# Two feed-forward stages: the routing of the slot tokens moved inside the first two dense blocks, five dense blocks and three routed blocks in place of four and four

## The chip, the cores and the metric

The kernel runs on one core of one Trainium2 chip. The metric is the device time of one execution in microseconds (us), the median of several runs. The core's engines are TensorE (PE; its weight loads are PEld), VectorE (DVE), ScalarE (ACT), GpSimd (POOL) and SyncE (SP), which here only issues transfers. Every engine works off its own instructions in order and waits on semaphores.

## The reference

Eight sequences of 512 tokens, 256 wide, go through a block of three parts: half a mixture-of-experts feed-forward, an attention-like layer with fast weights, and the same feed-forward again.

```python
logits = x @ gate_weight.T                       # 32 experts
probs = softmax(logits)
top_vals, top_idx = top_k(probs, 8)
cum = cumsum(top_vals / sum(top_vals))
num_keep = minimum(sum(cum < 0.8) + 1, 8)        # keep until 0.8 is reached
rw = top_vals * (arange(8) < num_keep); rw = rw / sum(rw)
combine = sum(one_hot(top_idx, 32) * rw[..., None], axis=1)
for each expert:                                 # INTER = 96
    g, u = split(x @ w_gu.T)
    out += (silu(g) * u) @ w_d.T * combine[:, e]
x = x + 0.5 * ffn(layernorm(x)); x = x + attn(layernorm(x)); x = x + 0.5 * ffn(layernorm(x))
```

Only the two feed-forwards are changed. The tolerance is met by splitting each float32 factor in a high and a low bfloat16 part and multiplying hi·hi, hi·lo and lo·hi.

## The kernel before

The 4096 tokens are eight blocks of 512 (four row tiles of 128). A feed-forward treats them in two ways. Four dense blocks (0, 2, 4, 6) go through all 32 experts: 3072 inner features are 24 tiles of 128 (`FT`), and for tile f TensorE multiplies gate and up (`up`, L936, six 512-column matmuls each into g and u), VectorE and ScalarE form h = silu(g)·u·c (`silu` L840, `times_up` L1173, `weigh` L1179), cut it in `h_hi` (ScalarE, `high`, L846) and `h_lo` (VectorE, `low`, L1184), and TensorE adds the down product of tile f-2 (`experts_out`, L972). The factor c comes from a matmul every third tile (`spread`, L956). Four sparse blocks (1, 3, 5, 7) are routed: each row is written into the slots of the experts it keeps, in DRAM (`scatter`, L789, eight indirect transfers of GpSimd per row tile), then pairs of slot tiles go through one expert each (`sparse`: transposes L984, gate and up L1009, down L1035), and the results are fetched (`fetch`, L797) and combined by VectorE (`combine`, L1210).

Each feed-forward is two stages, with all engines meeting between them. `route` (L176) loads the four sparse blocks, normalizes, transposes, and computes logits, choice, ranks and slots of their 16 row tiles. Beside it the down weights are loaded 1024 columns at a time and cut (`d_stage`, L348 and L307), and in the first feed-forward also the gate/up/down weights in 12 stages of 1536 columns (`stage`, L343 and L463), while ScalarE's queue clears the slot rows `xs` (L356). `mixed_ffn` (L568) then runs dense blocks 0 and 1, the pairs, and dense blocks 2 and 3. The scatter runs on GpSimd beside blocks 0 and 1, the fetch and the combining beside blocks 2 and 3. `PAIRS` is 80.

The order of the work is written out by hand: lists by tile number f say what each engine does besides the tile's own work. During a block the next dense block is prepared: moments at f=3, normalize at 8, its transposes at 9 and 11, logits at 14, then softmax, choice and weights to f=22 (the table `at` and the `if f ==` lines of `dense`). A buffer of sg, su, h has two places, h_hi and h_lo three.

## Time and profile before

| | us |
|---|---|
| median of 3 runs | 2523.83 (2522.01 to 2528.25) |
| profiled execution, its own time | 2524.38 |
| its span | 2522.6 |
| stretch of the first feed-forward, routing and dense stage | 3.29 to 836.2 |
| stretch of the second | 1736.8 to 2522.6 |

The profile is of one execution. Busy time of an engine is the time in which an instruction of it ran; idle time is put down to what ended it. A stretch's row gives its length and then each engine's busy time with the number of instructions. The granted clock (PEclk) is TensorE's, as a part of full speed. In the names of the trace the prefixes of the stages are shortened: `ffn1r_` is the first routing stage, `ffn_` both dense stages.

### The profile page before, as it was taken

What the parts mean: (1) busy time and instruction counts of PE and PEld (TensorE: products, weight loads), DVE (VectorE), ACT (ScalarE), POOL (GpSimd) and SP (SyncE); (2) the same over time, 40 slices, a digit from 0 to 9 for tenths busy, and PEclk for the clock granted to TensorE, in tenths of its full rate; (3) what the DMA queues carried; (4) which work ended last, traced back from release to release, by engine and by line L of the source; (5) the groups of instructions that cost most, each with busy time, mean ns of one, the idle gap of its engine ahead of it and who ended that gap; (6) DMA issues with size and microseconds to landing.
All of it is one profiled execution on the core that took longest, in us unless ns stands there. A gap on an engine that the chain in (4) does not pass through costs nothing. (4 is left out here: it accounts for less than half of the span.)

```text
span 2522.6 us, 49484 instructions
## 1 busy us (share of the span) xinstructions
PE 2051.8 (81%) x16906; PEld 1405.9 (56%) x16906; DVE 1616.8 (64%) x3675; ACT 1205.6 (48%) x2094; POOL 901.3 (36%) x760
## 2 busy tenths in 40 slices
PE   3099978889999487489898989746399978889997
PEld 3056656665655254377777777535265656665654
DVE  6566644444787576388888888634666734445887
ACT  3133335554322366388888888622133344553322
POOL 4147630000767344132323232223457610002666
PEclk9689989999999798699999999966599989999998
DMA  7801135554122243511111110042101045553121
GB/s 279 309 22 59 34 112 158 155 159 135 46 61 62 84 170 151 192 40 40 48 40 48 40 48 24 9 173 87 59 28 59 31 146 158 153 158 105 53 67 56
DMA packets 173062, 243.17 MB, mean 96 GB/s; under 512 B 25961, under 2 KB 136567, under 8 KB 170321
## 3 DMA queue, kind: packets, MB, share of 16 engines
q1 hardware_dynamic: 145424, 191.66, 23.8%
q0 software_dynamic: 24576, 28.11, 3.9%
q10 hardware_dynamic: 2880, 20.97, 2.1%
q8 instruction: 116, 1.90, 0.3%
q14 instruction: 66, 0.53, 0.1%
HBM read 145.39 MB, written 134.32 MB: 111 GB/s over the span
## 5 line engine op out<-in xcount | busy, mean ns | idle before, releaser
L797 POOL DMA_INDIRECT ffn_arena<-ys,ffn_route_idx x256 | 276.3, 1079 | 681.2 <-issue 354.1
L1844 ACT ACTIVATE scan_arena<-scan_ps 128x512 bf16<-128x512 f32 (+4 forms) x640 | 329.4, 579 | 78.2 <-PE scan_ps L1915 50.5
L840 ACT ACTIVATE ffn_sg<-ffn_g 128x512 f32<-128x512 f32 x192 | 114.4, 597 | 487.5 <-PE ffn_g L936 487.4
L789 POOL DMA_INDIRECT xs<-ffn_arena,ffn_route_idx x256 | 258.7, 1011 | 82.8 <-issue 82.8
L972 PE MATMUL ffn_out<-w_cut,ffn_h_hi 128*128 128x256 bf16 x1536 | 262.0, 273 | 6.8 <-DVE ffn_h_lo L1184 6.2
L1009 PE MATMUL ffn_u<-w_cut,ffn_arena 128*128 x1920 | 223.5, 251 | 53.5 <-issue 39.7
L936 PE MATMUL ffn_g<-ffn_x_hi,w_cut 128*128 128x512 bf16 x768 | 263.8, 385 | 2.8 <-ACT ffn_sg L840 2.8
L936 PE MATMUL ffn_u<-ffn_x_hi,w_cut 128*128 128x512 bf16 x768 | 261.3, 381 | 0.0
L1221 DVE TENSOR_TENSOR ffn_s_h<-ffn_s_sg,ffn_u 128x192 f32<-128x192 f32 x160 | 56.7, 354 | 316.5 <-ACT ffn_s_sg L875 316.5
L1915 PE MATMUL scan_ps<-scan_arena 128*128 128x128 bf16 x2688 | 238.9, 221 | 13.5 <-ACT scan_arena L1844 9.5
L1173 DVE TENSOR_TENSOR ffn_su<-ffn_sg,ffn_u 128x512 f32<-128x512 f32 x192 | 131.8, 686 | 174.3 <-PE ffn_u L936 166.3
L1915 PEld LDWEIGHTS scan_ps<-scan_arena 128*128 128x128 bf16 x2688 | 181.3, 98 | 70.4 <-ACT scan_arena L1844 24.3
L869 ACT ACTIVATE ffn_arena<-ffn_g 128x1024 bf16<-128x1024 bf16 x160 | 163.4, 1022 | 113.8 <-PE ffn_g L984 113.8
L1009 PEld LDWEIGHTS ffn_u<-w_cut,ffn_arena 128*128 128x128 bf16 x1920 | 136.4, 97 | 135.4 <-issue 112.8
L972 PE MATMUL ffn_out<-w_cut,ffn_h_lo 128*128 128x256 bf16 x768 | 209.4, 273 | 0.0
L972 PEld LDWEIGHTS ffn_out<-w_cut,ffn_h_hi 128*128 128x128 bf16 x1536 | 149.0, 98 | 65.7 <-DVE ffn_h_lo L1184 7.0
L1827 POOL TENSOR_TENSOR scan_arena<-scan_arena 128x256 f32<-128x256 f32 x32 | 23.2, 726 | 378.0 <-ACT scan_arena L1844 378.0
L936 PE MATMUL ffn_g<-ffn_x_lo,w_cut 128*128 128x512 bf16 x384 | 147.7, 385 | 0.0
L936 PE MATMUL ffn_u<-ffn_x_lo,w_cut 128*128 128x512 bf16 x384 | 146.5, 381 | 0.0
L1179 DVE TENSOR_TENSOR ffn_h<-ffn_su,ffn_c 128x512 f32<-128x512 f32 x192 | 130.7, 680 | 10.4 <-PE ffn_c L956 10.2
L1210 DVE SCALAR_TENSOR_TENSOR ffn_y_out<-ffn_arena,ffn_route_weight,ffn_y_out 128x256 f32<-128x256 f32 x256 | 128.8, 503 | 13.2 <-DMA ffn_arena<-ys,ffn_route_idx 5.9
L846 ACT ACTIVATE ffn_h_hi<-ffn_h 128x512 bf16<-128x512 f32 x192 | 119.6, 623 | 36.6 <-DVE ffn_h L1179 36.4
(350 smaller groups left out, 4365.4 us busy)
## 6 DMA issues: line engine op xcount, KB each, us to landing
ffn_arena<-xs SPq DMA_DIRECT2D x160, 256.0 KB, 3.0
ys<-ffn_y_out SPq DMA_DIRECT2D x160, 256.0 KB, 3.2
xs<-ffn_y_out ACTq DMA_DIRECT2D x20, 1024.0 KB, 5.8
cols<-qkv_cols SPq DMA_DIRECT2D x8, 1536.0 KB, 5.3
ffn1r_stage<-ffn_w_dram SPq DMA_DIRECT2D x12, 768.0 KB, 7.4
rows<-qkv_rows SPq DMA_DIRECT2D x8, 1036.0 KB, 8.2
scan_rows<-rows SPq DMA_DIRECT2D x32, 259.0 KB, 2.9
scan_cols<-cols SPq DMA_DIRECT2D x32, 256.0 KB, 2.7
```

Source lines behind the costliest of these rows:

```text
L789: pool.indirect_dma_start(xs, bass.IndirectOffsetOnAxis(ap=s.idx[:, k, j:j + 1], axis=0), s.xrow[:, k, :], None, bounds_check=SLOTS - 1, o ...
L797: pool.indirect_dma_start(back[:, k % 2, j, :], None, ys, bass.IndirectOffsetOnAxis(ap=s.idx[:, k, j:j + 1], axis=0), bounds_check=SLOTS - ...
L846: nc.scalar.activation(h_hi[:, f % 3, :], h[:, f % 2, :], ACT.Copy)\
L869: nc.scalar.activation(s_xT[:, n % 2, :], s_xT_ps[n % 2], ACT.Copy).then_inc(s_xT_done, 1)
L936: ins = nc.tensor.matmul(out[:, :], w(wp, f, a, kk), xp[:, b.j, kk, :], start=(kk == 0 and n == 0), stop=(kk == KK - 1 and n == 2))
L972: ins = nc.tensor.matmul(out_ps[tt // 2][:, tt % 2, :], hp, wp[:, cols], start=(f == 0 and n == 0 and tt % 2 == 0), stop=(f == FT - 1 and ...
L1009: ins = nc.tensor.matmul(s_gu_ps[n % 2][:, tt, :], xp, wp, start=(kk == 0 and m == 0), stop=(kk == KK - 1 and m == 2))
L1173: V.tensor_tensor(su[:, f % 2, :], sg[:, f % 2, :], u_ps[f % 2][:, :], ALU.mult)\
L1179: V.tensor_tensor(h[:, f % 2, :], su[:, f % 2, :], c_ps[:, :], ALU.mult)\
L1210: ins = V.scalar_tensor_tensor(mine, back[:, k % 2, j, :], s.weight[:, k, j:j + 1], mine, ALU.mult, ALU.add)
L1844: return nc.scalar.activation(out, in_, ACT.Copy, scale=scale)
L1915: return nc.tensor.matmul(out, lhsT, rhs, start=start, stop=stop, skip_group_check=check)
```

## The change

Blocks 0, 1, 2, 4, 6 are dense now and 3, 5, 7 are routed, so `HALF` is 3: dense blocks of rank 0, 1 and 2 stand ahead of the slot pairs, 3 and 4 behind them. `RT` falls from 16 to 12 and `PAIRS` from 80 to 64. `route` and the class `Routed` are gone. `mixed_ffn` is the only stage of a feed-forward, and does the routing itself: the sparse blocks are normalized, transposed and given logits during dense block 0 (`SPARSE_AT`), softmax to slots follows in tiles 0 to 8 of dense block 1, with ranks, bases and tables on TensorE at tiles 5, 6 and 7. The weight stages are cut as block 0 needs them: stages 0 and 1 by VectorE, the other ten by GpSimd, one every second tile. The down weights are loaded and cut 512 columns at a time, through one buffer, one piece per tile from tile 10 of block 0 to tile 1 of block 1. The clears, now 32 of 512 KB, are issued by SP between these loads. GpSimd makes `h_lo` of the even tiles of block 0 and of tiles 0, 2, 4 and 6 of block 1. The scatter waits for `idx_ready` and begins in block 1. The residual is written over `x_in`, so the load of a later block waits for the store of an earlier one. The weights of the slots (`weight_of`) are made in block 2.

```diff
--- before.py
+++ after.py
@@ -32,7 +32,7 @@
 
 QKV, RATES = 3 * D, 6
 
-DENSE, SPARSE = (0, 2, 4, 6), (1, 3, 5, 7)
+DENSE, SPARSE = (0, 1, 2, 4, 6), (3, 5, 7)
 HALF = (len(DENSE) + 1) // 2
 RT = len(SPARSE) * TPB
 ROWS = RT * P
@@ -43,10 +43,10 @@
 NOWHERE = float(1 << 20)
 GU_STEP = SPAN * W_TILE
 PLACES = 512
-DOWN_STAGE = 1024
+DOWN_STAGE = 512
 Y_RING = 4
 DOWN_COLS = EXPERTS * D
-ZERO_ROWS = 8
+ZERO_ROWS = 4
 BASE_LR_INV = math.log(math.expm1(0.01))
 UNITS, HEADS, CHUNKS = 4, 4, 8
 NS = (3.4375, -4.78125, 2.03125)
...
+class Prep:
+    def __init__(self, q, j, use, dense=None, sparse=None):
+        self.q, self.j, self.use, self.dense, self.sparse = q, j, use, dense, sparse
...
+        temps = sb("slot_temps", [P, 2 * STAGE + DOWN_STAGE])
+        stage = temps[:, 0:2 * STAGE].rearrange("p (j n) -> p j n", j=2)
+        d_stage = temps[0:INTER, 2 * STAGE:]
...
+        sparse_preps = [Prep(1 + i, 1, i, sparse=i) for i in range(NS_)]
+        dense_preps = [Prep(0, 0, 0, dense=blocks[0]), Prep(1 + NS_, 1, NS_, dense=blocks[1])]
+        for i in range(2, NB):
+            dense_preps.append(Prep(NS_ + i, i % 2, i // 2 + (NS_ if i % 2 else 0), dense=blocks[i]))
...
+        SPARSE_AT = (3, 7, 11)
+        DENSE_AT = (None, 15, 13, 9, 9)
+        DOWN_AT = 10
+
+        def low_on_pool(i, f):
+            return f % 2 == 0 and (i == 0 or (i == 1 and f < 7))
...
+        def down_of(i, f):
+            c = i * FT + f - DOWN_AT
+            return c if 0 <= c < NDOWN else None
...
+            def load_weights(c):
+                if first:
+                    if 2 <= c < 4:
+                        sp.wait_ge(w_cut, c - 1)
+                    elif c >= 4:
+                        sp.wait_ge(w_cut_pool, c - 3)
+                    sp.dma_start(stage[:, c % 2, :], w_dram[:, c * STAGE:(c + 1) * STAGE])\
+                        .then_inc(w_in[c % 2], 16)
+
...
+            def load_down(c):
+                if c >= 1:
+                    sp.wait_ge(d_cut, c)
+                sp.dma_start(d_stage[:, :], down_dram[:, c * DOWN_STAGE:(c + 1) * DOWN_STAGE]).then_inc(d_in, 16)
...
+            def clear(at):
+                if first:
+                    for n in at:
+                        sp.dma_start(xs[n * ZERO_ROWS * P:(n + 1) * ZERO_ROWS * P, :]
+                                     .rearrange("(p r) n -> p (r n)", r=ZERO_ROWS), nought)\
+                            .then_inc(zeroed, 16)
...
+            load_weights(7)
+            load_down(0)
+            load_weights(8)
+            clear(range(12, 18))
+            load_dense(1)
+            load_weights(9)
+            load_down(1)
+            load_down(2)
+            clear(range(18, 24))
+            load_weights(10)
+            load_down(3)
+            load_down(4)
+            clear(range(24, SLOTS // (ZERO_ROWS * P)))
...
+            def low(b, f):
+                pool.wait_ge(h_hi_done, b.tiles + (f + 1))
+                nc.gpsimd.tensor_tensor(h_lo[:, f % 3, :], h[:, f % 2, :], h_hi[:, f % 3, :], ALU.subtract)\
+                    .then_inc(h_lo_pool, 1)
...
+                    if f >= 1 and low_on_pool(i, f - 1):
+                        low(b, f - 1)
+                    if first and i == 0 and f % 2 == 0 and f // 2 + 2 < NSTAGE:
+                        cut_low(f // 2 + 2)
+                    for p, at in zip(sparse_preps, SPARSE_AT):
+                        if i == 0 and f == at + 1:
+                            rest_of_row(p)
+                    if down_of(i, f) is not None:
+                        down_low(down_of(i, f))
...
+            pool.wait_ge(idx_ready, 1)
...
+            def down_high(c):
+                act.wait_ge(d_in, 16 * (c + 1))
+                nc.scalar.activation(s.d_hi[:, c * DOWN_STAGE:(c + 1) * DOWN_STAGE], d_stage[:, :],
+                                     ACT.Copy).then_inc(d_hi_done, 1)
...
+            def rank():
+                pe.wait_ge(combT_ready, 2)
+                pe.wait_ge(consts_in, 16)
+                pe.wait_ge(filled, 1)
+                pe.wait_ge(chosen_ready, 1)
...
+                if first and b.blocks == 0 and f % 2 == 0:
+                    if f < 4:
+                        pe.wait_ge(w_cut, f // 2 + 1)
+                    else:
+                        pe.wait_ge(w_cut_pool, f // 2 - 1)
...
+                pe.wait_ge(d_cut, NDOWN)
+                pe.wait_ge(tab_read, 1)
...
+            ROUTE_AT = {5: rank, 6: bases, 7: table}
...
+                {0: [(route_probabilities,)], 2: [(route_choose,)], 3: [(route_match,)], 5: [(route_tiles,)],
+                 6: [(route_keys,)], 7: [(route_slots,)], 8: [(route_table,)], 9: [(moments, p2)],
...
         ys = nc.dram_tensor("ys", (SLOTS, D), F32, kind="Internal").ap()
         zeroed = nc.alloc_semaphore(name="zeroed")
 
-        def ffn(tag, src, dst, w_dram=None):
-            with ExitStack() as held:
-                s = Routed(lambda n, shape, dt: held.enter_context(nc.sbuf_tensor(f"{tag}_{n}", shape, dt)))
-                run(route, tag, s, src, d["route"], d["down_s"], xs, zeroed, w_dram)
-                run(mixed_ffn, tag, s, d["pick"], src, dst, xs, ys, zeroed)
-
-        ffn("ffn1", d["x"], x1, d["ffn_w"])
+        route_in = (d["pick"], d["route"], d["down_s"])
+        run(mixed_ffn, "ffn1", *route_in, d["x"], x1, xs, ys, zeroed, d["ffn_w"])
         run(qkv, x1, d["w_qkv"], d["b_lr"], by_block(cols), by_block(rows))
         run(scan, cols, rows, d["w"], d["wT"], o)
         run(project, by_block(o), x1, d["w_proj"], d["o_weight"], x2)
-        ffn("ffn2", x2, d["out"])
+        run(mixed_ffn, "ffn2", *route_in, x2, d["out"], xs, ys, zeroed)
 
 
 def kernel(L0_attn_x, L0_attn_w0, L0_attn_w1, L0_attn_w2, L0_attn_W_qkv, L0_attn_W_lr, L0_attn_b_lr,
```

SP's queue. Before, in the first routing stage, `ffn1r_d_stage` are loads of down weights and `ffn1r_stage` of the large weights:

```order
L267 DMA ffn1r_stage<-ffn_w_dram 128x1536
L273 DMA ffn1r_d_stage<-down_s_dram 96x1024
L267 DMA ffn1r_stage<-ffn_w_dram 128x1536
L273 DMA ffn1r_d_stage<-down_s_dram 96x1024
L267 DMA ffn1r_stage<-ffn_w_dram 128x1536 x3
```

Now, in block 0 of the first feed-forward; both kinds go to places of `slot_temps`, and L435 are the clears:

```order
L435 DMA xs<-ffn_arena 128x2048 x6
L398 DMA ffn_x_in<-x_dram 128x1024
L424 DMA ffn_slot_temps<-ffn_w_dram 128x1536
L430 DMA ffn_slot_temps<-down_s_dram 96x512 x2
L435 DMA xs<-ffn_arena 128x2048 x6
L424 DMA ffn_slot_temps<-ffn_w_dram 128x1536
L430 DMA ffn_slot_temps<-down_s_dram 96x512 x2
L435 DMA xs<-ffn_arena 128x2048 x8
L424 DMA ffn_slot_temps<-ffn_w_dram 128x1536
L430 DMA ffn_slot_temps<-down_s_dram 96x512 x9
```

The clears have come in, and each down load (96x512) stands behind six or eight of them or behind a large load.

ScalarE. Before, the last part of the routing stage, with the cuts of both kinds and the clears (L356) on its own queue, and nothing of the dense tiles:

```order
L356 DMA xs<-ffn_y_out 128x4096 x2
L348 ACTIVATE ffn_d_hi<-ffn1r_d_stage 96x1024
L343 ACTIVATE w_cut<-ffn1r_stage 128x1536
L356 DMA xs<-ffn_y_out 128x4096 x2
L348 ACTIVATE ffn_d_hi<-ffn1r_d_stage 96x1024
L343 ACTIVATE w_cut<-ffn1r_stage 128x1536
L356 DMA xs<-ffn_y_out 128x4096 x3
```

Now, three tiles of block 0 (silu into `sg`, the high part `h_hi`, then the cuts):

```order
L661 ACTIVATE ffn_sg<-ffn_g 128x512
L667 ACTIVATE ffn_h_hi<-ffn_h 128x512
L673 ACTIVATE w_cut<-ffn_slot_temps 128x1536
L635 ACTIVATE ffn_xT<-ffn_misc 128x512
L678 ACTIVATE ffn_d_hi<-ffn_slot_temps 96x512
L661 ACTIVATE ffn_sg<-ffn_g 128x512
L667 ACTIVATE ffn_h_hi<-ffn_h 128x512
L678 ACTIVATE ffn_d_hi<-ffn_slot_temps 96x512
L661 ACTIVATE ffn_sg<-ffn_g 128x512
L667 ACTIVATE ffn_h_hi<-ffn_h 128x512
L673 ACTIVATE w_cut<-ffn_slot_temps 128x1536
L678 ACTIVATE ffn_d_hi<-ffn_slot_temps 96x512
```

Each cut of down weights (`ffn_d_hi`) has come between the high part of one tile and the silu of the next.

GpSimd. Before, the start of the dense stage, where the scatter (L789) begins at once:

```order
L778 TENSOR_TENSOR ffn_rstd<-ffn_var_eps,minus_half 128x4
L784 TENSOR_TENSOR ffn_x_lo<-ffn_xT,ffn_x_hi 128x512 x2
L789 DMA xs<-ffn_arena,ffn_route_idx 20480x512 x8
L778 TENSOR_TENSOR ffn_rstd<-ffn_var_eps,minus_half 128x4
L789 DMA xs<-ffn_arena,ffn_route_idx 20480x512 x16
```

Now, tiles 10 to 13 of block 0:

```order
L558 TENSOR_TENSOR w_cut<-ffn_slot_temps,w_cut 128x1536
L564 TENSOR_TENSOR ffn_d_lo<-ffn_slot_temps,ffn_d_hi 96x512
L552 TENSOR_TENSOR ffn_h_lo<-ffn_h,ffn_h_hi 128x512
L564 TENSOR_TENSOR ffn_d_lo<-ffn_slot_temps,ffn_d_hi 96x512
L558 TENSOR_TENSOR w_cut<-ffn_slot_temps,w_cut 128x1536
L547 TENSOR_TENSOR ffn_arena<-ffn_xn,ffn_arena 128x4x256
L564 TENSOR_TENSOR ffn_d_lo<-ffn_slot_temps,ffn_d_hi 96x512
L535 TENSOR_TENSOR ffn_rstd<-ffn_var_eps,minus_half 128x4
L552 TENSOR_TENSOR ffn_h_lo<-ffn_h,ffn_h_hi 128x512
L564 TENSOR_TENSOR ffn_d_lo<-ffn_slot_temps,ffn_d_hi 96x512
```

The low cuts of large weights (L558), of down weights (L564), of rows (L547) and of h (L552) share one queue, and the scatter stands behind all of them.

## Rows read from the trace of the kernel before

**Rows 1.** The page, part 1: busy time, share of the span, instructions.

```profile
PE 2051.8 (81%) x16906; PEld 1405.9 (56%) x16906; DVE 1616.8 (64%) x3675; ACT 1205.6 (48%) x2094; POOL 901.3 (36%) x760
```

**Rows 2.** Stretches of the span: length, busy time per engine, clock, DMA share.

```profile
core 0: us, PE busy (x) PEld busy (x) DVE busy (x) ACT busy (x) POOL busy (x), PEclk, DMA share, GB/s
3.29:111.09 107.80, 25.90 (x133) 23.10 (x133) 67.12 (x175) 35.52 (x34) 40.14 (x18) 0.88 0.85 317
111.09:141.52 30.43, 13.35 (x52) 7.92 (x53) 10.49 (x56) 3.11 (x7) 11.37 (x11) 0.59 0.32 110
141.52:242.66 101.14, 99.62 (x612) 60.24 (x613) 66.26 (x140) 34.71 (x59) 60.52 (x59) 0.98 0.10 32
242.66:336.60 93.94, 93.42 (x589) 57.40 (x587) 63.93 (x136) 31.13 (x54) 63.40 (x62) 1.00 0.14 45
336.60:348.10 11.50, 0.00 (x1) 0.01 (x1) 1.29 (x2) 0.00 (x0) 5.84 (x6) 0.68 0.23 70
...
626.20:819.30 193.10, 189.90 (x1173) 113.88 (x1171) 155.34 (x310) 58.74 (x102) 135.49 (x126) 1.00 0.21 59
...
1736.80:1800.00 63.20, 25.63 (x133) 23.04 (x133) 42.23 (x163) 18.81 (x22) 30.81 (x17) 0.50 0.28 85
1800.00:1825.60 25.60, 12.68 (x53) 7.72 (x53) 10.40 (x56) 3.12 (x7) 11.27 (x11) 0.63 0.19 67
...
2021.70:2033.00 11.30, 0.02 (x1) 0.00 (x0) 1.29 (x2) 0.00 (x0) 5.84 (x6) 0.73 0.21 67
2033.00:2312.80 279.80, 248.05 (x2424) 169.60 (x2425) 126.63 (x321) 137.83 (x242) 1.05 (x1) 0.99 0.51 155
...
2505.70:2522.60 16.90, 0.00 (x0) 0.00 (x0) 9.02 (x18) 0.00 (x0) 5.75 (x6) 0.57 0.19 65
```

**Rows 3.** Timeline of TensorE: start, length, instruction; the c matmuls of second block 0.

```profile
1848.25 0.38 PE L956 MATMUL ffn_c<-ffn_combT,ffn_pick 96*128 96x512 bf16 x1
...
1860.17 0.38 PE L956 MATMUL ffn_c<-ffn_combT,ffn_pick 96*128 96x512 bf16 x1
...
1886.59 0.38 PE L956 MATMUL ffn_c<-ffn_combT,ffn_pick 96*128 96x512 bf16 x1
```

**Rows 4.** One line's instructions, 2030 to 2312: min/median/max ns, first and last start.

```profile
L869 ACT ACTIVATE ffn_arena<-ffn_g x80: 1005/1023/1024, 2034.2 to 2297.8; 128x1024 bf16<-128x1024 bf16 x80
```

**Rows 5.** The page, part 5: busy, mean ns of one, idle before.

```profile
L789 POOL DMA_INDIRECT xs<-ffn_arena,ffn_route_idx x256 | 258.7, 1011 | 82.8 <-issue 82.8
```

**Rows 6.** Timeline of VectorE and of SP's queue at the end.

```profile
2505.74 1.29 DVE L1192 TENSOR_TENSOR ffn_y<-ffn_out,ffn_x_in 128x512 f32<-128x512 f32 x2 [1.58 <-PE ffn_out L972]
...
2518.62 0.43 SPq L711 DMA_DIRECT2D out_dram<-ffn_y  x1
```

**Rows 7.** Groups of TensorE instructions: count, busy, mean ns, idle before.

```profile
L418 PE MATMUL ffn1r_rank_ps<-ffn1r_chosen,ffn1r_ones 128*128 128x480 bf16 (+14 forms) x15 | 3.4, 419 | 0.0
```

**Rows 8.** Timelines of ScalarE and GpSimd: cuts of down weights, x_lo.

```profile
126.18 1.16 POOL L784 TENSOR_TENSOR ffn_x_lo<-ffn_xT,ffn_x_hi 128x512 bf16<-128x512 f32 x1 [3.85 <-ACT ffn_x_hi L826]
...
1778.95 2.22 POOL L307 TENSOR_TENSOR ffn_d_lo<-ffn2r_d_stage,ffn_d_hi 96x1024 bf16<-96x1024 f32 x1 [2.11 <-ACT ffn_d_hi L348]
...
1784.68 1.06 ACT L348 ACTIVATE ffn_d_hi<-ffn2r_d_stage 96x1024 bf16<-96x1024 f32 x1 [3.19 <-DMA ffn2r_d_stage<-down_s_dram]
```

**Rows 9.** Transfers, 0 to 125 us: packets, MB, share; count, KB, us to landing.

```profile
q10 hardware_dynamic: 2880, 20.97, 42.0%
...
ffn1r_stage<-ffn_w_dram SPq DMA_DIRECT2D x12, 768.0 KB, 7.4
...
ffn1r_consts<-route_dram SPq DMA_DIRECT2D x1, 72.5 KB, 10.0
```

**Rows 10.** Timelines of VectorE and GpSimd, first routing stage.

```profile
71.19 1.76 DVE L463 TENSOR_TENSOR w_cut<-ffn1r_stage,w_cut 128x1536 bf16<-128x1536 f32 x1 [1.47 <-ACT w_cut L343]
...
72.11 2.81 POOL L307 TENSOR_TENSOR ffn_d_lo<-ffn1r_d_stage,ffn_d_hi 96x1024 bf16<-96x1024 f32 x1 [8.21 <-ACT ffn_d_hi L348]
...
72.86 2.09 DVE L474 TENSOR_SCALAR ffn1r_tot<-ffn1r_tot 128x16 f32<-128x16 f32 x1
```

975 lines of the change are left out of this document (459 added, 516 removed).

## The prediction

> **What bounds the kernel now.** I read the page first, then the table of stretches, then single lines. TensorE is busy 81% of the span [rows 1]. The table of stretches says where it is not, and for how long [rows 2]. The routing stage of the first feed-forward lasts 107.80 us with TensorE busy 25.90, that of the second 63.20 with 25.63. The prologue of the dense stage takes 30.43 and 25.60. Between the second dense block and the slot pairs lie 11.50 and 11.30 us with no matmul, and behind the last one 16.90 more. Elsewhere TensorE is full: 93.42 of 93.94 in a block, 189.90 of 193.10 in the last two, at a granted clock of 1.00. So inside a block a microsecond of TensorE work costs a microsecond, and outside one an idle microsecond can be had back. I call "tile" one of a block's 24 feature tiles: 11.92 us for three of them, 3.97 each; where the next block's transposes and gating logits fall in, six tiles take 26.42 instead of 23.84, so such a preparation costs TensorE 2.58 [rows 3].
>
> **The dense blocks and slot pairs.** One block per feed-forward changes sides. A full block is 24 tiles of 3.97 and one preparation, 98.0 (the table's 101.14 for the first holds its slow start too). Twice: +196.0. In return 80 pairs become 64. The 80 start 2034.2 to 2297.8, that is 263.6 over 79, 3.34 us a pair [rows 4]; 16 fewer, twice, is -106.8. Net +89.2.
>
> **The routing stage.** Its whole length goes, and the prologue stays. First feed-forward: before, the first c matmul of block 0 stood at 141.52, 138.2 after the stage's start at 3.29 (107.80 and 30.43). Now the stage begins with the dense prologue. I take 25.6 for it (the second one's; the first one's 30.43 had its x load behind the clears), and 1.8 for the cut of a weight stage that VectorE now does between less_max and probabilities (1.76 in [rows 10]): 27.4. Gain 110.8. The second cut lies beside the turn of the combine weights. Second feed-forward: 88.8 before (63.20 and 25.60), 25.6 now, gain 63.2. Together -174.0.
>
> **The scatter gap.** GpSimd needs 1011 ns and 82.8/256 of issue for each indirect transfer, 1.33 us [rows 5]. Ninety-six take 128 us. They start when the slots are known, about tile 8 of block 1, and twice stand behind a preparation that is not ready: about 5 us for the root and 14 for x_lo of block 3. 147 us is 37 tiles, and 40 are left before the pairs. So it just fits, 10 us to spare. What comes next is TensorE's wait for the residual of block 2 (1.29 us of VectorE plus hand-over, 2 us): 11.4 becomes 2, twice, -18.8. If the scatter ended 10 us later than I reckon, each further us would cost one.
>
> **The tail.** Before, the last two of 16 tiles were combined behind the last block: the residual ended at 2507.03 and the last store was issued at 2518.62 [rows 6]. With 12 tiles, three tile-steps each, combining ends at tile 42 of 48. The store then goes out 11.6 us earlier, twice: -23.2.
>
> **Extra work in blocks 0 and 1.** Three preparations of slot blocks at 2.58 are 7.7. Ranks, bases and tables on TensorE: 15 rank matmuls took 3.4 us [rows 7], 11 remain, at a higher clock, plus 20 small ones: 2.2. Twice: +19.8. VectorE has room on average (66.26 us of 101.14 busy in block 0, and half the early h_lo goes to GpSimd). The longest piece put in at once is the match of all 12 tiles at tile 3 of block 1. VectorE's whole routing stage was 42.23 us for 16 tiles in the second feed-forward; I take a ninth of it, 4.7, against 1.3 of room in that tile (63.93 of 93.94) and the 2 to 3 by which h_lo may trail: +1 each, +2. The weights of the slots (eight triples) move to block 2, where they are 12 tiles wide and not 16: nothing.
>
> **The down weights, one buffer now.** This is the step that costs. In tiles 10 to 25 ScalarE waits each tile for a load of 192 KB, cuts it high, GpSimd cuts it low, and only then SP may issue the next. The rows of the old stage give the round [rows 8]: GpSimd ended at 1781.17 and ScalarE started on the next load at 1784.68, 3.5 us for 384 KB; I take 3.0 for 192. ScalarE's cut is half of 1.06, GpSimd's 1.16 (x_lo, the same 512 columns), hand-over I take as 0.1: 4.8 us against the tile's 3.97. ScalarE issues in order, so its silu of the next tile stands behind. Fifteen rounds lose 12 us. Against that stand 5 us by which down_high may slip before TensorE feels it (to the next silu 2.2, from high to the out matmuls 3), and 5 us of preparation matmuls in the same tiles. Left: 2, and 3 more where both exps with their table loads and the probabilities meet GpSimd's operations. Second feed-forward: +5; bounds 0 and 12.
>
> **The same in the first feed-forward.** There the even tiles 10 to 18 also have a weight cut on GpSimd ahead of the down cut, 1.5 times 2.12, 3.2 us; five such rounds lengthen by 2.4, 12. And the 32 clears of xs, 512 KB each, go from ScalarE's queue to SP's, ahead of the down loads. Clears moved 20.97 MB with 42% of 125 us, 400 GB/s [rows 9], so six are 7.9 us and eight 10.5. Three groups stand directly ahead of loads 1, 3 and 5. The row of consts, 72.5 KB, shows what that is: it took 10.0 us to land, issued behind 3.6 MB on the same queue. By the issue order, load 1 then lands 6 us late, 3 lands 5 late, 5 lands 9 late: 20. With 12 for the plain rounds, 44; less 10 as above, and less 6 where the waits for cut and clear coincide: +28. The nearest row on the other side is the stage load, 768 KB in 7.4 us with clears beside it in another queue; alone it would move in 2 at 400 GB/s, so they cost it 5 at most. Bounds 8 (loads don't wait behind clears) and 50 (they all do, and nothing coincides).
> The Trainium skill says in "DMA: Bandwidth & Descriptors", section "Queues, rings and completion order", that an engine takes turns between queue rows and consumes one row in ring order; by it the old clears shared the engines with the loads, and the new ones hold them up whole, which speaks against this edit. The trace agrees with its 10.0 us for consts. By the opposite, the sum would be 20 us less.
>
> **GpSimd beside VectorE.** Sixteen h_lo per feed-forward move to GpSimd, at 1.16 us each. I cost them at nothing: the out matmuls that read them come two tiles behind, 3 us after the high part. That cover is gone when GpSimd is in a cut at the time. And a 16-column operation of VectorE took 2.09 us while GpSimd's cut ran from 72.11 to 74.92 [rows 10]; it ended with it. An h_lo subtract reads two tiles of SBUF, as that cut does.
> The Trainium skill, "SBUF — State Buffer", section "Who interferes with whom", has it that GpSimd and a VectorE operation with two SBUF inputs exclude each other for a whole instruction. By that rule each of some 40 GpSimd cuts in blocks 0 and 1 may hold VectorE for up to 3.2 us; the row agrees. My sum has 3 us for it; were none of it hidden, it would be rival C.
>
> **Sum.** -174.0 + 89.2 - 18.8 - 23.2 + 19.8 + 2 + 5 + 28 = -72.0. The profiled execution took 2524.38 us, span 2522.6; the runs' median is 2523.83, the same within 0.1%. So 2524.4 - 72.0 = 2452.4; I say 2452.
>
> **Rivals.** A, the forecast: 2440 to 2468, chance 0.50.
> B, the clears don't stand in the way, or ScalarE's wait is hidden better: the 28 falls to 8 and the 5 to 0: 2428. For it: TensorE has two g buffers and the h ring three. Against: consts' 10.0 us. 0.22.
> C, GpSimd becomes the engine that is waited for in blocks 0 and 1: 40 cuts with half of 1.2 us uncovered, +24, and the scatter ends 10 us late for it: 2484. For it: the 2.09 us for 16 columns. Against: 2 us of room in every tile. 0.24.
> D, slower than before: the two-engine exclusion at its worst. Each tile of blocks 0 and 1 has a GpSimd operation between high and out; if it lengthens every one of the 96 tiles by 1 us, that is +96, and 2549. It decides from 0.75 us a tile on. Against: VectorE's busy share there. 0.02.
> E, the stage doesn't overlap (the route waits hold TensorE in block 1, so that most of the 63.20 comes back twice): about 2520, within 0.3%. 0.02; the route matmuls wait for results that VectorE has two tiles earlier.
>
> **The numbers.** 0.3% (7.6 us) is about what a measurement of this kernel can tell from no change. Faster 0.96, same 0.015, slower 0.025. The range leaves out D, E and half of C's upper side: 2424 to 2485.
>
> **What would show it.** The first c matmul near 30.7; block 0 of the first feed-forward about 137 us, of the second 115, blocks 1 about 101, block 2 94, 2 us before the pairs, 226 us for them. ScalarE's idle ahead of d_hi released by the down load, long three times in the first feed-forward. If block 0 of the first takes 118, the clears were mis-sized (B); if TensorE waits on GpSimd's h_lo for tens of us, C; if it idles before the pairs, the scatter did not fit. Wrong altogether if the routing's idle time reappears in block 1.

## The result and the profile after: 2463 us, and where the 62 us came from

| | us | against the kernel before |
|---|---|---|
| kernel before, median of 4 runs | 2525.27 (2522.01 to 2528.25) | |
| changed kernel, median of 4 runs | 2462.95 (2462.01 to 2464.34) | 0.9754, 95% interval 0.9737 to 0.9771 |
| changed kernel, profiled execution | 2463.1, span 2461.3 | span 61.3 less |

The change makes the kernel 2.5% faster. The forecast was 2452, its own range 2440 to 2468. The first part of the page of the changed kernel, which answers to [rows 1]:

```profile
PE 2120.0 (86%) x16925; PEld 1428.5 (58%) x17106; DVE 1598.0 (65%) x3643; ACT 1211.6 (49%) x2120; POOL 829.7 (34%) x693
```

TensorE works 68 us more than before in a span 61 us shorter. The table of stretches of the changed kernel shows where; it has the columns of [rows 2]. In order: prologue, block 0, block 1, block 2 and the gap ahead of the pairs of the first feed-forward, then prologue, block 0 and block 1 of the second, then the stages between the two:

```profile
3.32:31.31 27.99, 13.91 (x52) 8.14 (x52) 13.58 (x58) 7.13 (x10) 5.24 (x5) 1.00 0.37 131
31.31:175.87 144.56, 116.46 (x672) 69.77 (x685) 82.72 (x167) 61.78 (x92) 73.62 (x45) 0.92 0.55 196
175.87:282.80 106.93, 101.28 (x631) 61.58 (x642) 70.57 (x209) 34.33 (x59) 62.40 (x61) 0.98 0.13 42
282.80:376.78 93.98, 92.84 (x578) 57.36 (x587) 68.05 (x149) 31.16 (x54) 50.47 (x48) 1.00 0.15 47
376.78:378.53 1.75, 0.00 (x0) 0.03 (x1) 1.28 (x2) 0.00 (x0) 0.00 (x0) 1.00 0.00 0
...
1698.04:1723.67 25.63, 12.71 (x51) 7.80 (x53) 10.33 (x56) 4.39 (x8) 5.20 (x5) 0.62 0.15 51
1723.67:1836.45 112.78, 108.59 (x672) 67.92 (x685) 67.95 (x167) 48.62 (x82) 42.36 (x35) 0.97 0.13 40
1836.45:1944.27 107.82, 101.60 (x630) 61.51 (x641) 70.08 (x209) 34.45 (x59) 62.47 (x61) 0.98 0.13 41
...
799.50:1698.00 898.50, 703.73 (x6880) 539.60 (x6944) 642.05 (x1371) 620.13 (x1112) 263.91 (x177) 0.92 0.23 79
```

The routing stages (107.80 and 63.20 us in [rows 2]) are gone, the prologues are 28.0 and 25.6, and the 11.50 us without a matmul ahead of the pairs are 1.75. The stretch that stands out is block 0 of the first feed-forward: 144.56 us with TensorE busy 116.46, where the same block of the second takes 112.78.

**A ruler for the blocks.** The c matmul comes every third tile, so the distance from one to the next is a clock for three tiles. I measure a block from its second c matmul to the second of the next. In the kernel before this is 98.16 in both feed-forwards. With three more preparations at 2.58 a block 0 without any stall would take 105.9, and a block 1 with 2.2 of rank work 100.4. (Two pieces of that length were never reached, though: 17.35 for tiles 21 to 24 was 18.2 at best in the runs here, and 6.7 for the way to tile 3 of block 1 was 8.2.) The changed kernel:

| tiles | 3-6 | 6-9 | 9-12 | 12-15 | 15-18 | 18-21 | 21-24 | to tile 3 of block 1 | sum |
|---|---|---|---|---|---|---|---|---|---|
| block 0 without a stall | 14.5 | 12.8 | 14.1 | 14.1 | 14.5 | 11.9 | 17.35 | 6.7 | 105.9 |
| second feed-forward | 14.5 | 12.8 | 14.1 | 14.2 | 14.5 | 12.0 | 19.0 | 9.8 | 110.9 |
| first feed-forward | 14.5 | 14.0 | 16.3 | 24.5 | 28.1 | 13.6 | 19.1 | 11.3 | 141.5 |

Twenty-four of the 35.6 us that are too many in the first feed-forward lie in tiles 12 to 18. ScalarE's timeline there, in order of time (start, length, instruction, idle before it and what ended that):

```profile
95.15 0.63 ACT L678 ACTIVATE ffn_d_hi<-ffn_slot_temps 96x512 bf16<-96x512 f32 x1 [6.20 <-DMA ffn_slot_temps<-down_s_dram]
...
111.94 0.63 ACT L678 ACTIVATE ffn_d_hi<-ffn_slot_temps 96x512 bf16<-96x512 f32 x1 [10.62 <-DMA ffn_slot_temps<-down_s_dram]
...
131.14 0.63 ACT L678 ACTIVATE ffn_d_hi<-ffn_slot_temps 96x512 bf16<-96x512 f32 x1 [13.05 <-DMA ffn_slot_temps<-down_s_dram]
...
178.88 0.63 ACT L678 ACTIVATE ffn_d_hi<-ffn_slot_temps 96x512 bf16<-96x512 f32 x1 [8.44 <-DMA ffn_slot_temps<-down_s_dram]
...
1838.99 0.63 ACT L678 ACTIVATE ffn_d_hi<-ffn_slot_temps 96x512 bf16<-96x512 f32 x1 [7.82 <-DMA ffn_slot_temps<-down_s_dram]
```

The first three are loads 1, 3 and 5, as forecast. (The sixteen down loads of a feed-forward are numbered 0 to 15.) The fourth and fifth, load 14 of either feed-forward, I had not seen coming. SP's queue shows what stands ahead of each. First around loads 3 and 5, then around load 14 of the second feed-forward (L435 are clears, L424 large weights, L430 down weights, L415 the store of the residual, L398 the load of a block's x):

```profile
97.41 5.74 SPq L435 DMA_DIRECT2D xs<-ffn_arena  x6
103.19 1.20 SPq L424 DMA_DIRECT2D ffn_slot_temps<-ffn_w_dram  x1
104.56 9.59 SPq L430 DMA_DIRECT2D ffn_slot_temps<-down_s_dram  x2
114.20 8.04 SPq L435 DMA_DIRECT2D xs<-ffn_arena  x8
122.28 1.22 SPq L424 DMA_DIRECT2D ffn_slot_temps<-ffn_w_dram  x1
123.54 1.41 SPq L430 DMA_DIRECT2D ffn_slot_temps<-down_s_dram  x1
...
1835.38 0.36 SPq L415 DMA_DIRECT2D out_dram<-ffn_x_in  x1
1835.80 0.42 SPq L430 DMA_DIRECT2D ffn_slot_temps<-down_s_dram  x1
```

Each of loads 3 and 5 stands behind six or eight clears and one large load. Load 14 stands behind a store that waits for the residual of block 0. ScalarE had asked for it at 1831.17, 4.6 us before it was issued.

### The profile page after: what moved, and what is told of

The parts are those of the page before. It is cut to its first block and busy times, and to the rows that moved or that the text cites. A ratio compares the mean times of both kernels' runs of the same rounds, so it can differ in the third digit from the quotient of the medians.

```text
span 2461.3 us, 48592 instructions
## 1 busy us (share of the span) xinstructions
PE 2120.0 (86%) x16925; PEld 1428.5 (58%) x17106; DVE 1598.0 (65%) x3643; ACT 1211.6 (49%) x2120; POOL 829.7 (34%) x693
## 5 line engine op out<-in xcount | busy, mean ns | idle before, releaser
L577 POOL DMA_INDIRECT ffn_arena<-ys,ffn_r_idx x192 | 205.5, 1071 | 570.5 <-DMA ys<-ffn_slot_temps 479.3
L866 PE MATMUL ffn_out<-w_cut,ffn_h_hi 128*128 128x256 bf16 x1920 | 330.9, 275 | 27.0 <-POOL ffn_h_lo L552 13.3
L825 PE MATMUL ffn_u<-ffn_x_hi,w_cut 128*128 128x512 bf16 x952 | 327.1, 385 | 0.7
L825 PE MATMUL ffn_g<-ffn_x_hi,w_cut 128*128 128x512 bf16 x879 | 305.4, 386 | 6.0 <-issue 2.4
L866 PE MATMUL ffn_out<-w_cut,ffn_h_lo 128*128 128x256 bf16 x960 | 263.8, 275 | 0.0
L1935 PE MATMUL scan_ps<-scan_arena 128*128 128x128 bf16 x2688 | 239.0, 221 | 17.6 <-ACT scan_arena L1864 9.5
L866 PEld LDWEIGHTS ffn_out<-w_cut,ffn_h_hi 128*128 128x128 bf16 x1920 | 186.6, 98 | 104.0 <-issue 16.3
L569 POOL DMA_INDIRECT xs<-ffn_arena,ffn_r_idx x192 | 197.1, 1026 | 64.2 <-issue 56.9
L903 PE MATMUL ffn_u<-w_cut,ffn_arena 128*128 x1536 | 178.0, 250 | 40.9 <-issue 29.6
L1220 DVE TENSOR_TENSOR ffn_slot_temps<-ffn_slot_temps,ffn_u 128x192 f32<-128x192 f32 x128 | 45.3, 354 | 234.0 <-ACT ffn_slot_temps L724 234.0
L1172 DVE TENSOR_TENSOR ffn_h<-ffn_su,ffn_c 128x512 f32<-128x512 f32 x240 | 163.4, 681 | 16.6 <-PE ffn_c L850 13.2
L825 PEld LDWEIGHTS ffn_u<-ffn_x_hi,w_cut 128*128 128x128 bf16 x960 | 95.0, 99 | 117.0 <-issue 6.3
L1178 DVE TENSOR_TENSOR ffn_h_lo<-ffn_h,ffn_h_hi 128x512 bf16<-128x512 f32 x208 | 148.0, 712 | 9.4 <-ACT ffn_h_hi L667 8.7
```

Of the source, the lines that this page charges most:

```text
L569: pool.indirect_dma_start(xs, bass.IndirectOffsetOnAxis(ap=s.idx[:, k, j:j + 1], axis=0), s.xrow[:, k, :], None, bounds_check=SLOTS - 1, o ...
L577: pool.indirect_dma_start(back[:, k % 2, j, :], None, ys, bass.IndirectOffsetOnAxis(ap=s.idx[:, k, j:j + 1], axis=0), bounds_check=SLOTS - ...
L825: ins = nc.tensor.matmul(out[:, :], w(wp, f, a, kk), xp[:, b.j, kk, :], start=(kk == 0 and n == 0), stop=(kk == KK - 1 and n == 2))
L866: ins = nc.tensor.matmul(out_ps[tt // 2][:, tt % 2, :], hp, wp[:, cols], start=(f == 0 and n == 0 and tt % 2 == 0), stop=(f == FT - 1 and ...
L903: ins = nc.tensor.matmul(s_gu_ps[n % 2][:, tt, :], xp, wp, start=(kk == 0 and m == 0), stop=(kk == KK - 1 and m == 2))
L1172: V.tensor_tensor(h[:, f % 2, :], su[:, f % 2, :], c_ps[:, :], ALU.mult)\
```

## The experiments

All edits are of the changed kernel; times are compared with its 2463 us, block 0 and block 1 by the ruler above.

How small a difference means something? The ratio to the kernel before has an interval of 0.17% to either side, 4 us, so a gain below that is not shown by the time of the whole alone. The ruler reads one profiled execution. The second feed-forward has the same code in the changed kernel and in the first two experiments, and there its block 0 took 110.9, 110.8 and 112.0, its block 1 104.7, 104.7 and 102.3. Most of this scatter is TensorE's granted clock. Here are tiles 9 to 12 of the first feed-forward with the clears behind, and then with the down loads first. In both TensorE waits 2.0 us for the same normalize, and the rest of the difference is busy time at a granted clock of 0.91 and of 1.00, where part of the stretch was at 1.2 GHz and not at 2.4:

```profile
75.52:93.54 18.02, 15.97 (x95) 9.65 (x94) 10.59 (x14) 5.68 (x9) 9.83 (x7) 0.91 0.35 119
...
74.31:90.63 16.32, 14.28 (x94) 9.25 (x93) 10.60 (x14) 7.24 (x13) 10.81 (x8) 1.00 0.32 99
```

So 1.7 us in three tiles can come and go with the clock, and a block's difference of 2 us or less says little by itself. The waits read line by line, and edits that add up or fail to, carry the argument.

### Clears behind the down loads, and clears in another queue

```diff
-            clear(range(12, 18))
             load_dense(1)
...
-            clear(range(18, 24))
...
-            clear(range(24, SLOTS // (ZERO_ROWS * P)))
...
             load_down(NDOWN - 1)
+            clear(range(12, SLOTS // (ZERO_ROWS * P)))
```

> The changed kernel with the last 20 clears of xs (the three groups that stood ahead of down loads 1, 3 and 5) issued on SP's queue behind the last down load; nothing else differs. Distances here are between the second c matmuls of two blocks: 141.5 us for block 0 of the first feed-forward in the changed kernel, 105.9 would be a block with three preparations and no stall. Theory 1 (loads wait behind clears on the same queue): the three long idles of ScalarE ahead of the down cuts, 6.2, 10.6 and 13.1 us, shrink to 1 to 2 each, block 0 falls by 20 to 26 to about 118, and the whole time to about 2440. Rival 2 (the clears matter only as bandwidth, the stall is the round load, cut high, cut low, load): block 0 stays above 135 and the time within 5 us of 2463. Rival 3 (the scatter now waits for the late clears): block 0 falls as in theory 1, but the gap ahead of the pairs grows above the 2.4 us it has now.

Measured: 2450.4 us, 12.5 less; block 0 fell by 14.3, to 127.2, and the pairs still begin 1.8 us after VectorE starts on the last residual, as before this edit, so the scatter did not wait for the late clears. ScalarE's waits for loads 1, 3 and 5:

```profile
95.09 0.63 ACT L676 ACTIVATE ffn_d_hi<-ffn_slot_temps 96x512 bf16<-96x512 f32 x1 [4.81 <-DMA ffn_slot_temps<-down_s_dram]
...
106.92 0.63 ACT L676 ACTIVATE ffn_d_hi<-ffn_slot_temps 96x512 bf16<-96x512 f32 x1 [5.86 <-DMA ffn_slot_temps<-down_s_dram]
...
118.27 0.63 ACT L676 ACTIVATE ffn_d_hi<-ffn_slot_temps 96x512 bf16<-96x512 f32 x1 [5.48 <-DMA ffn_slot_temps<-down_s_dram]
```

They shrank from 6.2, 10.6 and 13.1, but not to 1 or 2. So the clears were a cause, of 14 us and not of 20 to 26, and something else holds those same loads up by 5 us each.

The other queue, with two clears per tile on ScalarE:

```diff
                     if i == 0:
+                        if f < 16:
...
+                            clear(range(2 * f, 2 * f + 2))
                         if f % 2 == 0 and f // 2 + 2 < NSTAGE:
```

> The changed kernel with all 32 clears issued on ScalarE's queue, two per tile in tiles 0 to 15 of block 0 of the first feed-forward, and none on SP's. The same bytes move beside the same loads, in another queue. Theory 1 (order within a queue): the down loads no longer stand behind clears, block 0 falls from 141.5 to about 122 (ScalarE spends some 0.8 us per tile to issue two, of which little is on TensorE's path), time about 2444. Rival 2 (shared bandwidth holds the loads up whatever the queue): the loads during clears land as late as before, block 0 above 135, time 2458 to 2470.

Measured: 2454.5, block 0 133.4; the three waits are 6.0, 6.8 and 7.3 us. Clears beside the loads, but not ahead of them in their queue, give back 8 of the 14 us. I put that down to order within the queue; the other 6 are the clears' share of the transfer engines and of ScalarE's time, which this pair doesn't part. Nor is the 8 clean: the clears also come evenly now, eight of them from 97 to 122 us where the changed kernel issues 14, and no run kept the bunches and changed the queue alone. The Trainium skill, "DMA: Bandwidth & Descriptors", section "Queues, rings and completion order", has it that an engine serves the queues in turn and one queue in its order; the two runs agree, 8.1 us.

### The down loads ahead of the large ones

```diff
-            load_dense(1)
-            load_weights(9)
             load_down(1)
+            load_dense(1)
+            load_weights(9)
             load_down(2)
-            load_weights(10)
             load_down(3)
+            load_weights(10)
             load_down(4)
+            load_down(5)
             load_weights(11)
```

> The changed kernel with the last 20 clears behind the down loads, as in an earlier run, and down loads 1, 3 and 5 issued directly ahead of the weight loads 9, 10 and 11 (768 KB each) in place of directly behind them. One buffer. Theory 1 (with the clears gone from there, ScalarE still idles 8.0, and in the run with two buffers 6.8, 6.2 and 6.7 us ahead of the cuts of loads 1, 3 and 5; they stand in the queue behind a weight load and, for load 1, behind the 512 KB of the next block's x): the three idles fall to 2 or 3 us, and block 0 of the first feed-forward, second c matmul to second c matmul, from 127.2 to about 116; time about 2440. Rival 2 (GpSimd, which has a weight cut of 3.1 us ahead of the down cut in those same tiles, is the cause, and the loads only show it): block 0 above 123, time 2446 to 2451.

(The 8.0 us named there belong to load 14; with the clears behind, load 1 was waited for 4.81.) Measured: 2445.8, block 0 121.0, another 6.3 us less, between the two forecasts. The cuts of loads 1, 3 and 5 are these:

```profile
88.97 0.62 ACT L677 ACTIVATE ffn_d_hi<-ffn_slot_temps 96x512 bf16<-96x512 f32 x1
...
101.00 0.63 ACT L677 ACTIVATE ffn_d_hi<-ffn_slot_temps 96x512 bf16<-96x512 f32 x1 [4.34 <-DMA ffn_slot_temps<-down_s_dram]
...
111.01 0.63 ACT L677 ACTIVATE ffn_d_hi<-ffn_slot_temps 96x512 bf16<-96x512 f32 x1 [4.10 <-DMA ffn_slot_temps<-down_s_dram]
```

Load 1 is not waited for any more. Loads 3 and 5 still are, 4.3 and 4.1 us after 5.9 and 5.5: they follow loads 2 and 4 now, which stand behind the large loads, and with one buffer each is issued only when the one before has been cut. Over loads 1 to 5 ScalarE waits 11.4 us in place of 18.2, and tiles 12 to 15 are down to 14.06 us, no stall at all. Theory 1 holds in part: the order mattered, but two of the three waits did not go. Block 0 did not come to 116, because tiles 15 to 18 still take 19.7. Of the 6.3 us, 1.7 are the clock in tiles 9 to 12 (the two rows above). And load 1 has also got ahead of the 512 KB of the next block's x, so the rest belongs to that load and the large ones together.

### Two buffers for the down weights

```diff
-        d_stage = temps[0:INTER, 2 * STAGE:]
+        d_stage = temps[0:INTER, 2 * STAGE:].rearrange("p (j n) -> p j n", j=2)
...
-                if c >= 1:
-                    sp.wait_ge(d_cut, c)
+                if c >= 2:
+                    sp.wait_ge(d_cut, c - 1)
```

> The changed kernel with two buffers for the down weights in place of one, in both feed-forwards, the order of all issues unchanged. Theory 1 (the round of one buffer costs TensorE 5 us in block 0 of the second feed-forward and about 12 in the first, the clears the rest): block 0 of the second falls from 110.9 to about 106.5, of the first from 141.5 to about 128; time about 2446. Rival 2 (GpSimd, which makes low cuts of everything in order, is what is waited for, and the buffer only shows it): both stay within 2 us, time 2460 to 2464. Rival 3 (the clears hold up the loads wholly, so that a second buffer helps only where there are none): second falls by 4, first by less than 4; time about 2455.

Measured: 2452.3. Block 0 of the first feed-forward 133.2, of the second 110.4 (0.5 less), both blocks 1 1.9 less. So the round of one buffer costs next to nothing where no other transfer stands in the queue: there ScalarE's cuts of down weights come every 4.2 to 4.3 us where load follows load, and not every 4.8. In the first feed-forward the second buffer gives the loads a head start over the clears. The run with both edits tells this apart:

> The changed kernel with the last 20 clears behind the last down load and two buffers for the down weights: the edits of two earlier runs together (they gave block 0 of the first feed-forward 127.2 and 133.2 us in place of 141.5, and 12.5 and 10.6 us of the whole). Theory 1 (two separate causes: order behind the clears, and the round of one buffer): they add up, block 0 about 119, time about 2440. Rival 2 (a second buffer only gave a load a head start over the clears, the same cause cured twice): block 0 no lower than 125, time 2446 to 2449. Rival 3 (with both gone GpSimd's cuts are the round): block 0 about 122, TensorE's waits for GpSimd's h_lo above the 10 us of the run with the clears behind.

Measured: 2448.0, block 0 126.8, against 127.2 with the clears behind alone. Rival 2: the same cause cured twice. The blocks 1 took 104.7 and 100.4 here, with the same two buffers, so their 1.9 us less of the run before is within the scatter.

### Load 14 and the store

```diff
-            store(0)
             load_down(NDOWN - 2)
-            load_dense(2)
+            store(0)
             load_down(NDOWN - 1)
+            load_dense(2)
```

> The changed kernel with the store of block 0's residual issued behind the down load of piece 14 on SP's queue, where it stood ahead of it (and the load of the next dense block behind piece 15). Theory 1: the store waits for the residual of block 0, so the load behind it lands 8 us after ScalarE has come to its cut at tile 0 of block 1 (idle 8.44 us in the first feed-forward and 7.82 in the second, silu of the next tile behind it), and this, not the match at tile 3, begins the waits of block 1. Then that idle falls to 2 to 3 us, the distance from the first to the second c matmul of block 1 falls from 11.3 and 9.8 us to 7 or 8, and the time by 4 to 10 us, to 2453 to 2459. Rival 2: TensorE waits in block 1 for VectorE, which has the route's probabilities (2.65 us) and the residual (1.29) there; then under 1 us each, and 2461 to 2464.

Measured: 2460.4, 2.5 less. ScalarE's wait for load 14 fell from 7.82 to 2.58:

```profile
1834.17 0.63 ACT L678 ACTIVATE ffn_d_hi<-ffn_slot_temps 96x512 bf16<-96x512 f32 x1 [2.58 <-DMA ffn_slot_temps<-down_s_dram]
```

The way from the first to the second c matmul of block 1 fell to 8.2 in both (11.3 and 9.8). But in the first feed-forward tiles 3 to 6 of block 1 then took 17.8 where they had taken 15.4. About 1.5 of these 2.4 us are TensorE's busy time at a granted clock of 0.90 in place of 1.00; the rest is a longer wait for VectorE's h_lo (2.7 us after 1.8). In the second it was the other way round: 16.4 after 17.8, with a wait of 2.7 us for h_lo in both. So the wait for load 14 was real and cost 3.1 and 1.6 us on the way to tile 3; the wait for VectorE behind it is another one.

### The match in two parts, and h_lo on VectorE alone

```diff
-                {0: [(route_probabilities,)], 2: [(route_choose,)], 3: [(route_match,)], 5: [(route_tiles,)],
+                {0: [(route_probabilities,)], 2: [(route_choose,)], 3: [(route_wanted,)], 4: [(route_match,)], 5: [(route_tiles,)],
...
```

> The changed kernel with the match of the slot tokens split over two tiles of block 1: six of the 12 match steps at tile 3, six at tile 4 with the choice, the scaling at tile 10. Theory 1 (the 4.94 us of VectorE put in at once at tile 3 are what makes TensorE wait 5.0 and 5.4 us for h_lo in the two blocks 1): each block 1 falls by 3 to 5, from 102.3 and 104.7; time 2454 to 2458. Rival 2 (the waits come from VectorE's total work in tiles 0 to 4, or from the down loads at tiles 0 and 1): it falls by less than 1 each, or TensorE waits for the choice at its rank matmuls instead; time 2461 to 2466.

Measured: 2462.3, blocks 1 0.2 and 0.9 less, both within the scatter; TensorE waited 1.6 us for the choice at its rank matmuls, in place of 1.8 and 2.7 for h_lo. Rival 2. Split in this way, the 4.94 us of the match only move the wait.

```diff
         def low_on_pool(i, f):
-            return f % 2 == 0 and (i == 0 or (i == 1 and f < 7))
+            return False
```

> The changed kernel with every h_lo made by VectorE, none by GpSimd. Theory 1 (GpSimd, with its cuts of weights, down weights and rows in the same queue, makes TensorE wait 6.9 us for h_lo in block 0 of the first feed-forward, 0.6 in the second and 3 in each block 1): these go, and since a cut of down weights no longer stands behind an h_lo of 1.16 us, the round shortens too: 3 to 10 us less, 2453 to 2460. Rival 2 (half the early h_lo went to GpSimd because VectorE is full there): 12 more subtracts of 0.69 in block 0 and 4 in block 1 come on the path where VectorE has the route's work: 3 to 10 us more, 2466 to 2473. Rival 3, neither: within 3 us.

Measured: 2459.8, 3.2 less. In block 0 of the first feed-forward TensorE's waits for GpSimd's h_lo (6.9 us) are gone, and waits for h from VectorE have grown from 3.3 to 7.1: 1.8 less in all. Block 1 of the second feed-forward got 2.9 shorter. The ratio's interval overlaps that of the changed kernel, so this run alone says only that giving half the early h_lo to GpSimd bought nothing.

### All together, and what is left in tiles 15 to 18

> The changed kernel with four edits: the last 20 clears behind the down loads, two buffers for the down weights, the store of block 0's residual behind the last two down loads, the match of the slot tokens split over two tiles. If each takes away its own wait: 12.5 + 10.6 + 4 to 8 + 1 less than 2463, which is 2431 to 2435. If they overlap, because TensorE is then held by GpSimd's cuts and h_lo in block 0 and by VectorE in block 1: 2437 to 2442.

Measured: 2443.9, worse than either line of the forecast. The single gains (12.5, 10.6, 2.5, 0.6) don't add up, because two of them are the same. With the new order of the loads:

> The changed kernel with everything that has helped: clears behind, two buffers for the down weights, down loads ahead of the weight loads of the same tile, the store of block 0 behind the last down load, the match split over two tiles. Against 2443.9 of the run with four edits it has only the order of down loads and weight loads changed. Theory 1 (order in SP's queue is what was left): block 0 of the first feed-forward from 122.4 to 110 to 114, time 2433 to 2437. Rival 2 (GpSimd's cuts): above 119, time 2440 to 2444.

Measured: 2439.2, block 0 119.8, which is rival 2 by the block and between the two by the time; ScalarE no longer waits for a down load in it (0.13 us at most). What is left are 19.1 us in tiles 15 to 18 and 18.0 in tiles 9 to 12. In both TensorE waits for VectorE's normalize (2.7 and 2.0 us), of block 1 and of a routed block, and in both the granted clock of the stretch is 0.91, which is 1.7 us more of busy time than the same tiles take at 1.00 in the next run. The changed kernel already shows the slow normalize. VectorE's timeline has four normalizes in block 0 of the first feed-forward, and below them two of the second feed-forward:

```profile
41.03 4.14 DVE L1024 TENSOR_SCALAR ffn_xn<-ffn_x_in,ffn_mean_var,ffn_rstd 128x256 f32<-128x256 f32 x4
62.26 4.45 DVE L1024 TENSOR_SCALAR ffn_xn<-ffn_x_in,ffn_mean_var,ffn_rstd 128x256 f32<-128x256 f32 x4
82.09 5.29 DVE L1024 TENSOR_SCALAR ffn_xn<-ffn_x_in,ffn_mean_var,ffn_rstd 128x256 f32<-128x256 f32 x4
114.89 5.83 DVE L1024 TENSOR_SCALAR ffn_xn<-ffn_x_in,ffn_mean_var,ffn_rstd 128x256 f32<-128x256 f32 x4
...
1732.80 1.38 DVE L1024 TENSOR_SCALAR ffn_xn<-ffn_x_in,ffn_mean_var,ffn_rstd 128x256 f32<-128x256 f32 x4
1751.96 1.38 DVE L1024 TENSOR_SCALAR ffn_xn<-ffn_x_in,ffn_mean_var,ffn_rstd 128x256 f32<-128x256 f32 x4
```

Beside the second of them GpSimd's timeline has this:

```profile
61.66 3.10 POOL L558 TENSOR_TENSOR w_cut<-ffn_slot_temps,w_cut 128x1536 bf16<-128x1536 f32 x1 [2.65 <-ACT w_cut L673]
64.72 1.20 POOL L552 TENSOR_TENSOR ffn_h_lo<-ffn_h,ffn_h_hi 128x512 bf16<-128x512 f32 x1
```

The same instructions take 1.38 us in the second feed-forward, where GpSimd has no large weights to cut, and 4.1 to 5.8 in the first. The second normalize was held until the cut ended at 64.76 and again until the h_lo ended at 65.92, and ran to 66.71. Two more runs ask which engine to relieve.

> The same with every h_lo on VectorE. On the changed kernel that edit gave 3.2 us. If GpSimd is the engine that TensorE waits for once the loads are out of the way: 3 to 6 us less than the kernel without this edit. If VectorE now decides, since it has no idle time left that a load gave it: 2 to 6 us more.

Measured: 2431.6 us, ratio to the kernel before 0.9628 (0.9612 to 0.9644): 31 us less than the changed kernel, 7.5 less than without this edit. (I call it the best kernel below.) More than the 3 to 6 us forecast. Block 0 is 4.1 shorter, 115.8, and not because of waits for GpSimd's h_lo, of which the kernel without this edit had none left there: the normalizes still take 3.6 to 5.3 us, but TensorE waits 1.2 and 1.8 us for them in place of 2.0 and 2.7, and its clock stays at 1.00, which makes 1.7 us in each of the two stretches. The wait for GpSimd's h_lo that did go (2.4 us) stood in the first three tiles, which are 2.7 shorter. Both blocks 1 are at 100.4, the length without a stall (1.7 less each); block 0 of the second feed-forward is 2.3 longer.

```diff
-                    if first and i == 0 and f % 2 == 0 and f // 2 + 2 < NSTAGE:
-                        cut_low(f // 2 + 2)
...
+                    if i == 0 and f % 2 == 1 and f // 2 + 2 < NSTAGE:
+                        cut_low(f // 2 + 2)
```

The removed lines are GpSimd's, the added ones VectorE's.

> The kernel with clears behind, two buffers, down loads ahead of weight loads, late store and split match (2439.2 us, h_lo of even tiles still on GpSimd), with the ten low cuts of large weights on VectorE, at the odd tiles of block 0, instead of on GpSimd. Theory 1 (VectorE and GpSimd hold each other up: in the first feed-forward the four-part normalize takes 4.2, 4.5, 5.3 and 6.1 us on VectorE where GpSimd is in a weight cut of 3.1 us and what follows it, and 1.4 in the second, where there is none; TensorE's transposes wait for it): the normalizes fall to 1.4 to 2.5 us, and although VectorE gets ten cuts of 1.76 us, block 0 of the first feed-forward, second c matmul to second c matmul, falls from 119.8 to 109 to 114, time 2428 to 2434. Rival 2 (work is what counts, and VectorE gets 17.6 us more): block 0 at 120 or more, time 2439 to 2447.

Measured: 2434.4 us, ratio 0.9626 (0.9613 to 0.9639), the same as the last one. The normalizes are 2.21, 2.21, 1.37 and 2.18 us, and tiles 15 to 18 take 14.50, no stall: theory 1 for the normalize. VectorE has 17.6 us of work more, and block 0 is 1.8 shorter all the same, the first three tiles 2.7 shorter; block 1 is 1.7 longer. Block 0 came to 118.05, not to 114 or less: tiles 9 to 12 take 18.8, after 18.0. There TensorE's wait of 2.83 us at 80.06 is for GpSimd's h_lo, and its clock is at 0.91 (busy 15.8 us in place of 14.1 to 14.3). The two ways to part the engines were not combined.

| first feed-forward, block 0 | 3-6 | 6-9 | 9-12 | 12-15 | 15-18 | 18-21 | 21-24 | to 3 | sum |
|---|---|---|---|---|---|---|---|---|---|
| clears on ScalarE's queue | 14.5 | 14.2 | 18.4 | 19.4 | 21.3 | 15.3 | 19.0 | 11.2 | 133.4 |
| clears behind | 14.5 | 14.0 | 18.0 | 18.7 | 16.6 | 15.2 | 19.1 | 11.2 | 127.2 |
| and down loads first | 14.5 | 14.0 | 16.3 | 14.1 | 19.7 | 13.2 | 19.0 | 10.2 | 121.0 |
| and two buffers, store late, match split | 14.5 | 14.0 | 18.0 | 14.1 | 19.1 | 12.8 | 19.2 | 8.2 | 119.8 |
| and all h_lo on VectorE | 15.7 | 13.2 | 15.5 | 14.1 | 16.5 | 12.7 | 19.0 | 9.1 | 115.8 |
| or weight cuts on VectorE instead | 15.1 | 13.8 | 18.8 | 14.1 | 14.5 | 14.4 | 19.2 | 8.2 | 118.1 |

## Why the prediction was right, and where it was not

| term | forecast | measured |
|---|---|---|
| routing stages go | -174.0 | -173.4 |
| two dense blocks more | +196.0 | +196.3 |
| 32 pairs fewer | -106.8 | -112.1 |
| gap ahead of the pairs | -18.8 | -19.4 |
| tail | -23.2 | -23.2 |
| six preparations, ranks | +19.8 | +19.9 |
| match in blocks 1 | +2 | +6.3 |
| first three tiles of blocks 0 | 0 | +5.7 |
| down weights, second feed-forward | +5 | +5.0 |
| down weights and clears, first feed-forward | +28 | +35.6 |
| stages between | 0 | -2.0 |
| sum | -72.0 | -61.3 |

The forecast number lay inside its range, but 11 us below the measured one, and these 11 us have their places in the table. By the stretches it had named, block 0 came to 144.6 and 112.8 us for about 137 and 115, blocks 1 to 106.9 and 107.8 for 101, block 2 to 94.0 for 94, and the pairs to 222.7 for 226.

The terms that come straight from rows held. The prologues are 27.99 and 25.63 for 27.4 and 25.6. The gap and the tail came as the residual and the last store said. The ranks cost 2.2 a block, as the blocks 1 of the best kernel show (100.39 in both, against 98.16). The scatter fitted with room to spare: its last transfer began at 360.21, 16.6 us before the residual of block 2, where I had reckoned 10.

**The pairs.** The mean of [rows 4], 3.34 us, was the wrong price. By the starts of the same copies in the kernel before, the first eight pairs take 22.4 us and each further eight 27.2, so a pair that is left out saves 3.40 and not the mean of all; the measured difference is 3.5 a pair, as the first eight are shorter now too (21.0). The pairs of the second feed-forward now:

```profile
L718 ACT ACTIVATE ffn_arena<-ffn_g x64: 1004/1023/1024, 2040.6 to 2248.1; 128x1024 bf16<-128x1024 bf16 x64
```

**Down weights and clears, first feed-forward.** The mechanism was right, and the place: three long waits of ScalarE, for loads 1, 3 and 5, behind clears. Rivals B, D and E fall. The parts of the 28 were not right. The clears ahead of the loads were put at 20; taking them away gave 14.3. The plain rounds and the even rounds were put at 12 each, less 16; a plain round takes 4.2 to 4.3 us and not 4.8, and the second feed-forward and the two buffers show that it costs next to nothing. What was missing are the large loads of 768 KB (and the 512 KB of x) on the same queue, 6.3 us with 1.7 of the clock in it: I counted their cut on GpSimd and not their transfer ahead of the small load. Missing too is the normalize held up by GpSimd, and the clock. In tiles 12 to 15 TensorE was idle for 8.6 us (the 24.51 less its busy 15.93), and in tiles 15 to 18 for 8.7, never more than 4.6 at a time; ScalarE's idles of 10.6 and 13.1 stand behind them. TensorE's clock then fell to the lower of its two levels, 1.2 GHz, for part of tiles 15 to 18: the granted clock there was 0.76, and TensorE was busy 19.43 us.

```profile
90.52:115.03 24.51, 15.93 (x93) 9.69 (x93) 8.70 (x21) 8.12 (x12) 10.70 (x8) 0.93 0.58 214
115.03:143.17 28.14, 19.43 (x96) 11.09 (x99) 10.82 (x13) 9.64 (x17) 13.86 (x9) 0.76 0.56 204
```

With the clears behind, tiles 15 to 18 have the granted clock of 1.00 and 14.72 us of busy time, so 4.7 of the 14.3 us of that run are the clock's and not the waits' own:

```profile
112.21:128.80 16.59, 14.72 (x99) 9.68 (x97) 8.63 (x12) 7.14 (x13) 10.95 (x8) 1.00 0.27 84
```

**Down weights, second feed-forward.** The 5 us were right by luck. In tiles 3 to 21, which hold eleven of the sixteen loads, the block lost 0.2 us, so the round, 4.2 to 4.3 us and not 4.8, was hidden there. The 5 us are 1.7 in tiles 21 to 24, where TensorE waits 1.44 for VectorE's combine weights, and 3.1 on the way to tile 3 of block 1. Of these, 1.6 went when load 14 no longer stood behind the store; the other 1.5 stayed. I had read the issue order of the first feed-forward and not asked, of the store in the same list, what it waits for.

**The match.** Put at 1 us a block; blocks 1 lost 1.9 and 4.3 beyond the ranks, 1.5 of the 4.3 at a granted clock of 0.90. The piece was sized well (4.94 us for 4.7), but not alone: VectorE comes to it late from the probabilities at tile 0 and the load that ScalarE waits for. That lateness is argued, not shown: splitting the match gave 0.2 and 0.9, and two buffers 1.9 in each in one run and nothing steady in the next. Only the run with every h_lo on VectorE, late store, two buffers and split match brought both blocks to 100.4.

**The first three tiles.** In block 0 they lost 4.7 and 1.0 us; I had costed them at nothing. In the first feed-forward a weight cut of 3.10 and a root of 1.01 stand on GpSimd ahead of the first h_lo, and TensorE waits 2.6 us for it. With all h_lo on VectorE they fell by 2.7 and 1.0.

**GpSimd beside VectorE.** I took 3 us and left the rest to rival C. C as I wrote it (24 us, and the scatter late) did not come. But TensorE waits for GpSimd's h_lo in block 0 and at the head of block 1, which these rows of waits show (total, times, longest), with the waits for the normalize:

```profile
PE ffn_out L866 <- POOL ffn_h_lo L552: 10.0, 4, 3.3
PE ffn_misc L769 <- DVE ffn_xn L1024: 6.9, 3, 3.9
```

**Stages between.** They are untouched. From the last down product of the first feed-forward to the first c matmul of the second, the runs here have 929 to 934 us, so the 2 us say nothing.

## What to carry to other kernels

A queue of transfers is a list in order: before a small load is put on it, name what stands ahead, its bytes and also what its issue waits for. Here clears cost block 0 14 us, large loads 6, and a store that waits for a result 3 on the way into block 1. A second buffer gave a head start, 8 of the 14 us, and next to nothing more (0.4) once the clears were out of the way. And work given to a second engine to relieve the first is only worth it if the two can run at the same time; here half of h_lo on GpSimd bought nothing, and taking it back, once the loads were out of the way, gave 7.5 us. Short idles cost twice: where TensorE's clock fell after them, the work behind took longer too, 4.7 us in one stretch.

## What the runs showed of the hardware

A four-part normalize of VectorE (float32, SBUF to SBUF, 128x256 each) took 1.38 us alone and 4.14 to 5.83 beside GpSimd's cuts of large weights (3.10 us) and the down cuts or h_lo behind them (1.20). In the best kernel the first of its parts ran from 99.42 to 102.07 while the cut ran from 98.82 to 101.92, so a part waits until GpSimd's instruction is over:

```profile
98.82 3.10 POOL L557 TENSOR_TENSOR w_cut<-ffn_slot_temps,w_cut 128x1536 bf16<-128x1536 f32 x1 [1.31 <-ACT w_cut L672]
...
99.42 2.65 DVE L1023 TENSOR_SCALAR ffn_xn<-ffn_x_in,ffn_mean_var,ffn_rstd 128x256 f32<-128x256 f32 x1
```

The operations that read one side from PSUM (`times_up`, `weigh`, 0.69 us) kept their length beside the same cuts. VectorE's own h_lo subtracts, with two inputs in SBUF, were held as well: seven of 208 in the changed kernel took 1.1 to 2.75 us and not 0.69, 5.3 us more in all. The longest lies beside two GpSimd instructions:

```profile
1777.60 1.16 POOL L564 TENSOR_TENSOR ffn_d_lo<-ffn_slot_temps,ffn_d_hi 96x512 bf16<-96x512 f32 x1 [3.86 <-ACT ffn_d_hi L678]
1778.71 2.12 POOL L547 TENSOR_TENSOR ffn_arena<-ffn_xn,ffn_arena 128x1024 bf16<-128x1024 f32 x1
...
1778.64 2.75 DVE L1178 TENSOR_TENSOR ffn_h_lo<-ffn_h,ffn_h_hi 128x512 bf16<-128x512 f32 x1
```

The prediction spoke of operations with two SBUF inputs only, and so looked at h_lo; the four normalizes lost more, 14.2 us, though the row it had in hand, of 2.09 us in [rows 10], was a tensor_scalar. The Trainium skill, "SBUF — State Buffer", section "Who interferes with whom", also counts VectorE's tensor_scalar among the operations that can take the port pair shared with GpSimd, when its operands meet the conditions of a two-port mode, and says that whoever comes first holds it for the whole instruction. The rows agree: 2.65 us for one part that takes 0.40 in the second feed-forward.
